# Four graph layers on one core: early weights and wider keys ahead of the nucleus stage, and its output summed by accumulating stores

### What is the reference?

```python
h = relu(layernorm(x));  x = x + elu(gat_hidden(h) @ W_out + b_out)      # layer 0, 16 heads
h = relu(layernorm(x))                                                   # layer 1, "nucleus"
R = (adj + I) / rowsum
Z, Xf, Xa = 0, h, h
for s in range(2):
    A = top_p_softmax((Xa @ W1) @ W2 @ (Xa @ W3).T)                      # top p of 0.9
    Xf, Xa = R @ Xf, A @ Xa
    Z = Z + Xf @ U1[s] + Xa @ U2[s]
x = x + layernorm(h + Z) * gamma + beta
h = relu(layernorm(x));  x = x + relu(masked_attention(h))               # layer 2
h = relu(layernorm(x));  x = x + mlp(gat_heads(h))                       # layer 3, 8 heads
```

### Which lines change?

In `mix_and_nucleus_front`, W_out, its bias and the factors of the keys are loaded by the heads' SyncE list as soon as the last head's values are gathered. Keys and queries are made for four tiles at once, keys into partitions 0 to 63 of one bank and queries into 64 to 127 of another, and ScalarE instead of VectorE moves them.

In `nucleus_steps`, `sum_y` is gone. A store sets `y` in DRAM to the normal tiles; ScalarE copies each Z into one of two tiles, and GpSimd's queue stores it with an add. The folds of layer 2's weights stand behind the first adjacency product, and some work at the end of each step stands in another order.

In `DotFront` the buffers `n1` and `hs` have four tiles instead of two, and the first four norms stand ahead of the last copies of the step.

```diff
-            def keys(t):
-                pe.wait_ge(nt_ready, t + 1)
-                if t >= 2:
-                    pe.wait_ge(kq_moved, t - 1)
-                accumulate(nc, core.bank(6 + t % 2)[0:A, 0:P], [(W3[:, k], nT[:, t % 2, k]) for k in range(KD)])
-                accumulate(nc, core.bank(6 + t % 2)[0:A, P:2 * P], [(W12[:, k], nT[:, t % 2, k]) for k in range(KD)]) \
-                    .then_inc(kq_done, 1)
+            def keys(c):
+                pe.wait_ge(nt_ready, (c + 1) * TC)
+                if c:
+                    pe.wait_ge(kq_moved, 2 * c)
+                for k in range(KD):
+                    nc.tensor.matmul(core.bank(6)[0:A, :], W3[:, k], nT[:, c % 2, k], start=(k == 0), stop=(k == KD - 1))
+                    last = nc.tensor.matmul(core.bank(7)[A:2 * A, :], W12[:, k], nT[:, c % 2, k], start=(k == 0),
+                                            stop=(k == KD - 1))
+                last.then_inc(kq_done, 1)
...
+            def move_keys(c):
+                act.wait_ge(kq_done, c + 1)
+                for s, bank in enumerate((core.bank(6)[0:A, :], core.bank(7)[A:2 * A, :])):
+                    nc.scalar.activation(KQ[0:A, s, c * BANK:(c + 1) * BANK], bank, ACT.Copy).then_inc(kq_moved, 1)
...
+            sp.dma_start(y_dram.rearrange("t p d -> p t d"), XA[:, :, :]).then_inc(y_begun, 16)
...
+            def add_z(g):
+                pool.wait_ge(z_moved, g + 1)
+                if g >= T:
+                    pool.wait_ge(y_added[g % 2], g // 2 * 16)
+                pool.dma_start(y_dram[g % T, :, :], ys[g % 2][:, :], accum_op=ALU.add).then_inc(y_added[g % 2], 16)
...
-                if g == 0:
-                    fold(2)
-                    fold(3)
-                    fold_biases()
                 r_product(g, 0, 6)
...
                 r_product(g, 14, T)
+                if g == 0:
+                    fold(2)
+                    fold(3)
+                    fold_biases()
...
-            def sum_y(g):
-                dve.wait_ge(z_done, g + 1)
...
-                nc.vector.tensor_tensor(ys[:, :], zbank(g), ys[:, :] if g >= T else XA[:, g], ALU.add).then_inc(y_ready, 1)
...
+            def move_z(g):
+                act.wait_ge(z_done, g + 1)
+                if g >= 2:
+                    act.wait_ge(y_added[g % 2], g // 2 * 16)
+                nc.scalar.activation(ys[g % 2][:, :], zbank(g), ACT.Copy).then_inc(z_moved, 1)
...
+                    if n == 0 and g == T:
+                        move_post(END, 1)
...
-                    if n == 1 and g == T:
-                        move_post(END, 1)
```

More of the change, by code:

```diff
@@ L181, in setup @@
     nc = core.nc
-    s = core.sem("identity_ready")
+    s = core.sem("identitz_moved")
     with nc.Block() as block:
@@ L675, in graph_attention, with __init__, load, mix_and_nucleus_front @@
     return hid
-def mix_and_nucleus_front(core, m, hid, x_dram, w_dram, b_dram, x1_dram, w1t_dram, w2_dram, w3_dram):
+class MixInputs:
+    def __init__(self, core, m, sems, w_dram, b_dram, w1t_dram, w2_dram, w3_dram):
+        self.w_in, self.fold_in = sems
+        self.W = core.take(KD * D, m.big_c + 8 * D).rearrange("p (k d) -> p k d", k=KD)
+        self.b = core.take(D)
+        self.W1T, self.W2 = core.take(D, m.w + 2 * BANK + 2 * T), core.take(W2N)
+        self.W3 = core.take(KD * W2N, m.w + 3072).rearrange("p (k a) -> p k a", k=KD)
+        self.drams = (w_dram, b_dram, w1t_dram, w2_dram, w3_dram)
+    def load(self, sp):
+        w_dram, b_dram, w1t_dram, w2_dram, w3_dram = self.drams
+        sp.dma_start(self.W[:, :, :], w_dram).then_inc(self.w_in, 16)
+        sp.dma_start(self.b[:, :], b_dram).then_inc(self.w_in, 16)
+        sp.dma_start(self.W1T[0:W2N, :], w1t_dram).then_inc(self.fold_in, 16)
+        sp.dma_start(self.W2[0:W2N, :], w2_dram).then_inc(self.fold_in, 16)
+        sp.dma_start(self.W3[:, :, :], w3_dram).then_inc(self.fold_in, 16)
+def mix_and_nucleus_front(core, m, hid, ins, x_dram, x1_dram):
     nc = core.nc
@@ L683, in mix_and_nucleus_front @@
     X = core.take(T * D, m.ring).rearrange("p (t d) -> p t d", t=T)
[L684 to L689, removed]
+    nT = core.take(2 * KD * BANK).rearrange("p (u k n) -> p u k n", u=2, k=KD)
+    W3, W1T, W2, W, b = ins.W3, ins.W1T, ins.W2, ins.W, ins.b
+    W12 = core.take(KD * A, m.w + KD * A).rearrange("p (k a) -> p k a", k=KD)
+    rest = core.take(2 * D, m.w + 1664).rearrange("p (u d) -> p u d", u=2)
     XS = core.take(T * D, 0).bitcast(BF16).rearrange("p (t s d) -> p t s d", t=T, s=2)
     yb, lo, ex, o = (core.take(2 * D, m.big_c + 2 * D * n).rearrange("p (u d) -> p u d", u=2) for n in range(4))
-    W = core.take(KD * D).rearrange("p (k d) -> p k d", k=KD)
-    b = core.take(D)
+    hT = core.take(2 * D, m.big_c + 8 * D + KD * D + D).rearrange("p (u k n) -> p u k n", u=2, k=KD)
     XA = hid
@@ L773, in _ @@
                     pe.wait_ge(fold_moved, 1)
-                if 0 <= t - KEYS < T:
-                    keys(t - KEYS)
+                if t >= KEYS and (t - KEYS) % TC == TC - 1:
+                    keys((t - KEYS) // TC)
         @block.gpsimd
@@ L807, in _ @@
                     middle_part(n - 1)
+                if t >= 3 * TC and t % TC == 0:
+                    move_keys(t // TC - 3)
             middle_part(T - 1)
+            move_keys(QUARTERS - 1)
         @block.vector
@@ L847, in move_normal @@
                 dve.wait_ge(nt_done, t + 1)
[L848 to L857, removed]
+                if t >= 2 * TC and t % TC == 0:
+                    dve.wait_ge(kq_done, t // TC - 1)
+                nc.vector.tensor_copy(nT[:, t // TC % 2, :, t % TC * P:(t % TC + 1) * P],
+                                      core.bank(4 + t % 2).rearrange("p (k n) -> p k n", k=KD)).then_inc(nt_ready, 1)
             move_hidden(0)
@@ L862, in _ @@
                 .then_inc(fold_moved, 1)
-            for t in range(T + OUT):
+            for t in range(T + TURN):
                 if t + 1 < T:
@@ L982, in load_y, with bias_on_gpsimd @@
     def load_y(self, sp, c):
+        for added in self.m.y_added:
+            sp.wait_ge(added, 16 * (T + (c + 1) * self.TC) // 2)
         span = slice(c * self.TC, (c + 1) * self.TC)
         sp.dma_start(self.Y[:, span, :], self.y_dram[span, :, :].rearrange("t p d -> p t d")).then_inc(self.y_in[c], 16)
[L986 to L989, removed]
+    def bias_on_gpsimd(self, pool, c):
+        if c == 0:
+            pool.wait_ge(self.g_in, 32)
+        pool.wait_ge(self.x_in[c], 16)
+        for t in range(c * self.TC, (c + 1) * self.TC):
             self.nc.gpsimd.tensor_tensor(self.x1(t), self.x1(t), self.beta[:, :], ALU.add).then_inc(self.biased, 1)
@@ L1073, in hidden @@
             act.wait_ge(self.nmr2_ready, t + 1)
[L1074 to L1077, removed]
+            if t == 0:
+                act.wait_ge(r_done, 2 * T)
+            if t >= 4:
+                act.wait_ge(self.turned, t - 3)
+                act.wait_ge(self.c_ready, t - 3)
+            nc.scalar.activation(self.hs[:, t % 4], self.Y[:, t], ACT.Relu, bias=col(self.nmr2, t), scale=col(self.rstd2, t)) \
                 .then_inc(self.h_ready, 1)
@@ L1112, in turn @@
             for k in range(KD):
-                last = nc.tensor.transpose(core.bank(t % 2)[:, k * P:(k + 1) * P], self.hs[:, t % 2, k * P:(k + 1) * P],
+                last = nc.tensor.transpose(core.bank(t % 2)[:, k * P:(k + 1) * P], self.hs[:, t % 4, k * P:(k + 1) * P],
                                            m.ident[:, :])
@@ L1167, in nucleus_steps @@
     hT = core.take(2 * D).rearrange("p (s k n) -> p s k n", s=2, k=KD)
-    ys = core.take(D)
     xfs = [core.take(D), core.take(D)]
+    ys = [core.take(D), core.take(D, m.w + 2 * KD * W2N + N)]
     small = core.take(56, m.free)
@@ L1188, in nucleus_steps @@
     dead = type("Dead", (), {})()
-    dead.exp, dead.between, dead.masked, dead.flags = Es, B, masked, ramp + sign
-    front = DotFront(core, m, dead, y_drams[1], x_dram, gamma_dram, beta_dram, fold_dram[KD, :, :], bv_dram)
+    dead.exp, dead.between, dead.masked, dead.flags, dead.xf = Es, B, masked, ramp + sign, XF[:, 0:4]
+    front = DotFront(core, m, dead, y_dram, x_dram, gamma_dram, beta_dram, fold_dram[KD, :, :], bv_dram)
     SCALE = 1.0 / float(D) ** 0.5
@@ L1206, in nucleus_steps @@
     xf_stored = [sem(f"xf_stored{u}") for u in range(2)]
-    p_done, ht_ready, kq_done, kq_moved, z_done, y_ready = (sem(n) for n in (
-        "post_turned", "post_hT", "keys", "keys_moved", "z", "y"))
+    p_done, ht_ready, kq_done, kq_moved, z_done, z_moved = (sem(n) for n in (
+        "post_turned", "post_hT", "keys", "keys_moved", "z", "z_moved"))
     G = 4
@@ L1289, in _ @@
             sp.dma_start(XF[:, :, :], xf_dram.rearrange("t p d -> p t d")).then_inc(f_in, 16)
-            store_y(END - 1)
             sp.wait_ge(m_done, T)
-            for c in range(QUARTERS - 1):
+            sp.wait_ge(y_begun, 16)
+            for c in range(QUARTERS):
                 load_xa(c)
```

(136 more changed lines are left out.)

72 lines of the change are left out of this document (26 added, 46 removed).

### Where does the old version spend its time?

The page is one execution under the profiler, slowest core; times in us unless marked ns, Lnnn a source line. Parts: engine busy times, 40 slices in busy tenths (PEclk is TensorE's granted clock), DMA queues, the critical chain, the costliest instruction groups (busy, mean ns, idle before and its releaser), DMA issues. The chain is left out here.

```text
span 3532.9 us, 39449 instructions
## 1 busy us (share of the span) xinstructions
PE 3190.9 (90%) x14712; PEld 1346.1 (38%) x14712; DVE 2656.6 (75%) x3718; ACT 2092.8 (59%) x2205; POOL 537.2 (15%) x274
## 2 busy tenths in 40 slices
PE   7799999797799999786999999889999998899988
PEld 3222222263344444442444444444444443322223
DVE  4699999676999999858999999762422334388884
ACT  2577777445899999627998998232111112377762
POOL 1167666330000000000000000110000000011100
PEclk9899999897899999997999999999999999999999
DMA  6100000212112111122111111220111104100101
GB/s 161 38 30 30 36 24 36 70 44 72 18 31 41 31 30 33 27 75 92 37 44 39 36 36 36 84 81 24 42 45 45 45 33 104 40 25 24 65 25 48
DMA packets 120325, 165.82 MB, mean 47 GB/s; under 512 B 38696, under 2 KB 72360, under 8 KB 115048
## 3 DMA queue, kind: packets, MB, share of 16 engines
q1 hardware_dynamic: 82560, 138.91, 11.4%
q0 software_dynamic: 37632, 25.17, 4.9%
HBM read 158.36 MB, written 30.87 MB: 54 GB/s over the span
## 5 line engine op out<-in xcount | busy, mean ns | idle before, releaser
L204 PE MATMUL banks<-arena 128*128 128x512 f32 (+4 forms) x2736 | 950.0, 500 | 55.9 <-ACT arena L1761 12.0
L653 PE MATMUL banks<-arena 128*32 128x512 f32 x7168 | 812.3, 600 | 65.0 <-DVE arena L532 45.1
L1577 DVE SCALAR_TENSOR_TENSOR arena<-arena 128x2048 bf16<-128x2048 f32 x272 | 642.4, 2362 | 1.1
L204 PEld LDWEIGHTS banks<-arena 128*128 128x128 f32 (+3 forms) x2736 | 431.2, 174 | 525.6 <-issue 466.2
L1722 ACT ACTIVATE arena<-arena 128x2048 uint8<-128x2048 f32 x240 | 480.1, 2001 | 149.2 <-DVE arena L1595 91.0
L1727 ACT ACTIVATE arena<-arena 128x2048 int8<-128x2048 f32 x240 | 478.4, 1993 | 0.0
L1414 PE MATMUL banks<-arena 128*128 128x512 f32 x1024 | 447.0, 594 | 17.2 <-ACT arena L1742 17.2
L653 PEld LDWEIGHTS banks<-arena 128*32 128x32 f32 x7168 | 207.1, 110 | 635.5 <-issue 386.8
L397 ACT ACTIVATE banks<-arena 128x1024 f32<-128x1024 f32 x330 | 369.1, 1119 | 124.1 <-DVE arena L532 120.5
L1365 PE MATMUL banks<-arena 128*128 128x512 bf16 (+1 forms) x1280 | 424.4, 479 | 0.0
L532 DVE SCALAR_TENSOR_TENSOR arena<-banks,arena 128x1024 f32<-128x1024 f32 x330 | 388.2, 1218 | 13.0 <-PE banks L653 0.9
(11 more groups left out here) (172 smaller groups left out, 2647.1 us busy)
## 6 DMA issues: line engine op xcount, KB each, us to landing
arena<-adjT POOLq DMA_DIRECT2D x48, 512.0 KB, 14.3
arena<-c SPq DMA_DIRECT2D x24, 1024.0 KB, 4.5
arena<-adjT SPq DMA_DIRECT2D x16, 1024.0 KB, 6.3
arena<-adj SPq DMA_DIRECT2D x16, 1024.0 KB, 5.1
arena<-x SPq DMA_DIRECT2D x12, 1024.0 KB, 9.9
x<-arena SPq DMA_DIRECT2D x32, 256.0 KB, 2.0
y<-arena SPq DMA_DIRECT2D x32, 256.0 KB, 3.4
arena<-L_U SPq DMA_DIRECT2D x4, 1024.0 KB, 7.7
```

The lines of the kernel that those rows point to most:

```text
L204: last = nc.tensor.matmul(out, lhsT, rhs, start=(n == 0), stop=(n == len(pairs) - 1))
L653: last = nc.tensor.matmul(sums(par, b)[i * Q:(i + 1) * Q, :], Vs[:, par, jt, b * Q:(b + 1) * Q], tile_[:, i * BANK:(i + 1) * BANK], start= ...
L1577: return own.put(nc.vector.scalar_tensor_tensor(masked[:, :], Es[u][:, :], tables[u][:, PLUS, h:h + 1], Es[u][:, :], ALU.is_gt, ALU.mult, ...
```

### How long did it take before?

| what | us |
|---|---|
| time, median of 3 (lowest, highest) | 3536.72 (3533.08, 3539.15) |
| profiled execution | 3535.09 |
| its span | 3532.9 |

### Faster or slower?

The edit saved 1.2% of the run time.

| | us |
|---|---|
| before, median of 4 (lowest, highest) | 3535.86 (3533.08, 3539.15) |
| after, median of 4 (lowest, highest) | 3495.09 (3494.86, 3495.10) |
| ratio, 95% interval | 0.9884 (0.9867 to 0.9901) |

The kernel is 40.8 us faster, 1.2%. The profiled spans differ by 39.6 us (3532.9 and 3493.3). To see where they went, both traces are cut at the same pieces of work: the first product of the mixing stage, the first logits of a step, the end of the first threshold search of a tile, and the first product of layer 2's attention. The lengths are differences of the starts of those rows, in us.

A forecast was written before the change was run, and what follows sets the result against it. Taken as bound by VectorE's threshold search from 800 to 2233 us, TensorE close behind, and by TensorE in the stages either side. Gains 18 + 12 + 10 + 5 + 8 = 53 us give 3484 us, range 3460 to 3512.

The forecast's parts named there:

- the first search: First search round: with the folds after the adjacency product, most of ScalarE's 8.54 and 7.70 us waits goes, 12 us gained.
- the front of layer 2: Stage behind the search: four buffers let hidden tiles be made ahead, ending TensorE's 5.60 us wait; 8 us with slower first products.
- wide keys: Stage ahead: paired column-tile products cost about 3.5 us per four tiles instead of 7.8; about nine tiles on path, 10 us.
- early weights: Stage ahead: weights loaded during the last heads remove TensorE's 9.47 us wait; first x tile must still land, so 8 us.
- Search rounds: 26 full rounds: VectorE loses a 0.69 us sum, 16 us net, taken as 10 for ScalarE's copy and TensorE's share.
- Between the steps: Between the two search steps: row maximum waits 5.37 us for logits queued behind a product; earlier copy gives back 5 us.
- The rival: Accumulating stores in GpSimd's queue delay the adjacency product some 5 us in each of 13 rounds: 3550 us; slower 0.05.

### Why was the forecast right in direction and 11 us too low?

The forecast was 3484 us, by a sum of 53 us; measured were 3495.09 us, 40.8 less than before. Faster and the range (3460 to 3512) held. Two terms failed, three came out larger than forecast, and one gain of 6.1 us had no term. That the time lies within 11 us is in part luck: the two failed terms alone were some 33 us too high.

**The main cause of the gain**, 17.0 of 40.8 us, is the order of TensorE's and ScalarE's lists in the first search. Before, ScalarE's copies of the weight folds and of the adjacency product stood ahead of the sums that VectorE's search needs, and waited 8.54 and 7.70 us for TensorE's products. With the folds behind the adjacency product they wait for nothing, and the stretch from the first logits to the end of the first search fell from 89.1 to 72.0 us. With the folds and their copies put back alone the kernel took 3512.09 us, 17.0 more, with waits of 8.52 and 7.49 us again. The forecast had this mechanism, sized at 12 us; both waits went whole (16.2 us), and taking "most" of them was too careful.

**The step that failed: the front of layer 2 was to gain 8 us, and the stretch that holds it lost 15.2.** The wait of 5.60 us for the second hidden tile did go. But GpSimd's list now holds its bias additions behind the last accumulating store, which waits for ScalarE's last copy of Z. So twelve additions run back to back, for 12.85 us, in just the moment at which VectorE must work, and one VectorE instruction of 128 elements beside them lasts 13.15 us; TensorE stands 14.25 us behind it. With the additions paced by the tiles, and nothing else changed, that instruction took 2.76 us and the kernel 3483.79 us, 11.3 less. The forecast looked at what the store does to DMA loads in GpSimd's queue, and not at what else in that list the store would move. That the store's place put the additions there is read from the trace; what the paced additions show is the price of their running in one burst. Why one instruction was held through all twelve stays open. Before, the same additions began at 2316.00 us and ran for 13.95 us; VectorE waited for TensorE until 2320.17 us and then worked beside them, busy for 9.36 of the 9.78 us that were left, with three instructions at about twice their length (1.38 to 1.50 us instead of 0.69) and none held for long.

**The second step that failed: wide keys were to bring 10 us on TensorE, and brought none that can be seen.** One of the four blocks became as short as forecast, 3.6 us for four tiles instead of 7.8, at a granted clock of 1.00; the other three took 5.1 to 5.4 us at 0.68 or 0.69, which the forecast did not have. But what TensorE did save, some 13 us of work, did not shorten the stage either. What failed is the premise that TensorE would go on bounding it. Before, TensorE worked without a gap from 725 to 776 us (51.00 of 51.00 us), so there it did; with shorter products VectorE, ScalarE and GpSimd set the pace. With keys made tile by tile again and moved by VectorE, and the weights still loaded early, the stage took 114.0 us, against 117.5 with the wide ones and 124.5 before, and TensorE waited 3.3 us instead of 15.3 for the norms. So the early weights carry what this stage gained: they were forecast at 8 us, and the mixing product began 9.5 us sooner in its stage.

**Search rounds: forecast 10 us, measured 16.0, for two reasons and not one.** The forecast priced the dropped sum's own time on VectorE, and cut it from 16 to 10 us because ScalarE gets a copy and TensorE's share was near 97%; that share is so in the second step (533.85 of 553 us), while in the first it is 93% (535.94 of 578). With one such sum added back on other data, 8.0 us of the rounds came back, so this part was priced about right. The other 8 us, which had no term, came in rounds 14 and 30, where the sum had also waited 5.35 and 3.51 us for TensorE's Z with the search behind it; this is read from the traces.

**Between the steps: forecast 5 us, measured 6.5.** With ScalarE's copy of the last turned tile put back later, the stretch took 71.3 us instead of 66.0 in a single run, so 5.3 are its place. Another 6.1 us, which the forecast did not have, came at the end of step 1 (48.3 to 42.2 us): a Z product of 7.03 us that had run almost wholly after the last search, where TensorE alone set the end, now stands ahead of the point at which TensorE had waited 3.50 us for VectorE. This is read from the two traces; no run had this order put back.

**The rival**, that accumulating stores would hold up the adjacency loads and lengthen each round by some 5 us, did not come: a full round of step 1 fell from 41.93 to 41.65 us. Its price of 3550 us is 3484 plus 13 times 5 us, so it keeps all the other gains and not, as the forecast says, none of them; without them the same delay would end near 3602 us.

### What carries over to other kernels?

In a kernel of in-order lists, ask of each moved instruction what now stands behind it and what that will meet: the best part here (17 us) and the worst (11 us, given back by pacing) both came from order, with the same work done. An engine that never stands still bounds a stage only until its work is shorter than its neighbours' chain; before pricing shorter work on an engine, look at what its neighbours would make it wait for. GpSimd arithmetic that stands behind a store in the same list cannot start before the store does: see where that burst lands, and spread it over the tiles where VectorE is on the path.

### What did the runs show of the hardware?

A VectorE instruction on 128 elements lasted 13.15 us beside twelve GpSimd additions (12.85 us) and 2.76 us beside two (2.45 us), against 0.16 us for the same instruction on the next tile, with no addition beside it. The Trainium skill, "SBUF — State Buffer", section "SBUF: two separate sides", says that the port pair shared by VectorE and GpSimd is an exclusive lock, which a VectorE instruction with two SBUF inputs, as this one, contends for with a GpSimd instruction that reads SBUF, and that whichever starts first holds it for its whole instruction. The trace agrees that VectorE is fully blocked, but here the block lasted through a run of twelve instructions and not one (12.85 us over twelve is 1.07 us each), and by the rows VectorE's instruction had started 0.28 us ahead of the first addition; the measurement decides.

Two float32 products of 64 columns each, into the two halves of the output partitions, started together and took 3.6 us for four tiles with 512 columns at a granted clock of 1.00, and 5.1 to 5.4 us where the granted clock was 0.68 or 0.69; one after the other, tile by tile, they took 1.96 us a tile at 1.00.
